# Three attention layers on one core: softmax reciprocals by way of DRAM instead of by TensorE in layers 1 and 2

## The chip, the cores and the metric

The kernel runs as one program on one core of a Trainium2 chip. Its engines are TensorE (PE in the profile; PEld is its weight load), VectorE (DVE), ScalarE (ACT), GpSimd (POOL) and SyncE (SP, which here only issues transfers). Each has its own instruction queue, worked off in order, and they meet at semaphores. The metric is the device time of a run in microseconds (us), lower is better. Three runs of the kernel before took 671.75, 671.82 and 676.46 us, median 671.82.

## The reference

The input x is 2 batches of 512 tokens of 128 numbers. A mixture of experts is added to it (layer "L0" of the reference, not touched here), and then three causal attention layers with 16 heads of 64 and one shared key and value head. What matters is this part, the same in each of the three:

```python
q = (xn @ Wq).reshape(b, n, HEADS, DIM_HEAD).transpose(0, 2, 1, 3)
k = jnp.concatenate([nk, k], axis=1)        # nk, nv: one "null" key and value ahead of the tokens
v = jnp.concatenate([nv, v], axis=1)
sim = jnp.einsum('bhid,bjd->bhij', q, k) * SCALE
sim = sim + attn_bias
sim = jnp.where(causal, neg, sim)
attn = jax.nn.softmax(sim, axis=-1)
out = jnp.einsum('bhij,bjd->bhid', attn, v)
out = out.transpose(0, 2, 1, 3).reshape(b, n, HEADS * DIM_HEAD)
return ln(out @ Wout, g_out)
```

The softmax is not normalised before it meets the values. The kernel computes exp(sim) times the values, and multiplies the result by one over the row's sum afterwards. That reciprocal is what the change is about.

## The kernel before

**Steps.** A layer is 8 steps; a step is 128 query rows of one batch (`STEPS = 8`, `Step(layer, c)`, numbered through all layers by `layer * STEPS + c`). Step c works on w = 128 * (c // 2 + 1) key columns, so steps 0 and 1 have w = 128, steps 2 and 3 have 256, 4 and 5 have 384, 6 and 7 have 512. Below, layers are 0, 1 and 2. Steps 0 to 3 are called narrow: two heads share one PSUM bank (a "lot" of two heads, line 128). Steps 4 to 7 are called wide: a lot is one head.

**One step, by head.** The loop over the 16 heads h is the clock of all engines. For each lot TensorE computes the scores (two matmuls, `keys,q_stack` and `keys,q_ones`), VectorE adds the bias and finds the maximum (line 1027, "logits"), ScalarE takes the exponential and the row's sum (line 692), TensorE transposes the result three heads later (line 1397, `T_LAG = 3`), ScalarE or VectorE copies it to SBUF (lines 706, 1036), and TensorE multiplies it by the values for four heads at once, five heads later (`probs_t,values`, `AV_LAG = 5`). Scores for lot i wait for the logits of lot i-2, since there are two score banks.

**Side work.** In between, every engine does the rest: the projection of the next step's queries and keys, and the end of the step before. Where each piece stands is a table of head numbers (lines 78 to 87), one for each engine and for wide and narrow, for example `project_output=10, keys_t=10` for TensorE. What is written first in `step()` comes first where two stand at one head: the end of the step before, then the next step's work.

**The reciprocals, before.** `reciprocals` (VectorE, at h = 11 for heads 0 to 7 and at h = 3 of the next step for heads 8 to 15) makes `r_denom`, one number for each of 128 rows and 8 heads, with rows on partitions. The result of the value product, `av_bank`, has rows on the free axis and (head, channel) on partitions. So GpSimd spreads each reciprocal over 64 columns (`r_b`, line 533), TensorE transposes four 128x128 tiles of that (line 1439), ScalarE copies the bank into `o_t` (line 683), and VectorE multiplies `av_bank` by it in place (`normalize`, line 1064). There are two such halves in each step. The weights of the null key, `null_w`, are transposed too (one TensorE transpose, line 1445, and one VectorE copy, line 1068). `project_output` then needs both halves of `o_t` and `null_wt`: 8 fp32 matmuls with `w_o` (each is two instructions in the trace) and one with `null_out`.

**The keys.** `split_keys` (VectorE, at h = 10 in wide steps and 5 in narrow ones) writes `k_split` for the next step; `keys_t` on TensorE (h = 10 wide, h = 8 narrow) waits for it, and VectorE then writes `keys` (line 1003).

## Time and profile before

| what | value |
|---|---|
| median of three runs | 671.82 us |
| the profiled execution: its time | 667.88 us |
| the profiled execution: span from first to last instruction | 666.1 us |
| PE busy | 611.9 us (92%) |
| DVE busy | 503.1 us (76%) |
| ACT busy | 465.4 us (70%) |
| POOL busy | 321.7 us (48%) |
| chain that ended last, by engine | PE 65%, DVE 13%, issue 10%, ACT 9% |
| mean granted TensorE clock | 0.986 |

The shares of busy time are means over stages that differ: the wide steps and the narrow ones have to be read apart. Ends of matmuls are modelled and overlap, so the distance between the starts of two groups says what a group costs, not its own length.

### The profile page before, as it was taken

How to read it: one execution, taken by the hardware profiler on the slowest of the kernel's cores; microseconds unless marked ns; L12 is line 12 of the kernel's file. 1: busy time of each engine (PE TensorE's matmuls, PEld its weight loads, DVE VectorE, ACT ScalarE, POOL GpSimd, SP SyncE). 2: the span in 40 equal slices, each digit the busy share in tenths (PEclk: the TensorE clock that was granted, in tenths of full speed). 3: DMA queues.
4: the chain of work that ended last, by engine and by line, in shares of the span. 5: the costliest groups of instructions: out<-in, count | busy, mean ns of one | idle time of the engine just before them, and what ended most of it. 6: DMA issues, size and time to landing. Idle time of an engine off the chain costs nothing.

```text
span 666.1 us, 13852 instructions
## 1 busy us (share of the span) xinstructions
PE 611.9 (92%) x4190; PEld 459.1 (69%) x4190; DVE 503.1 (76%) x1783; ACT 465.4 (70%) x1321; POOL 321.7 (48%) x388
## 2 busy tenths in 40 slices
PE   6988858899999999898999999999889899999996
PEld 3556636667777777666777777777666677777774
DVE  3664568887766868799888887777898888787763
ACT  1534557678778787678777868787677876877862
POOL 3332256354233244677576465362777656546200
PEclk7998979999999999999999999999999999999999
DMA  6810403999996000600000000000000000000000
GB/s 135 234 65 1 126 1 107 180 119 208 197 136 224 36 1 5 249 3 1 1 1 1 2 1 1 2 1 1 1 1 6 5 6 1 5 5 1 5 1 8
DMA packets 26920, 34.82 MB, mean 52 GB/s; under 512 B 4816, under 2 KB 15440, under 8 KB 26848
## 3 DMA queue, kind: packets, MB, share of 16 engines
q1 hardware_dynamic: 21424, 25.01, 11.7%
q10 hardware_dynamic: 5424, 8.93, 10.4%
q8 instruction: 35, 0.57, 0.3%
q14 instruction: 37, 0.30, 0.1%
HBM read 25.03 MB, written 8.91 MB: 51 GB/s over the span
## 4 chain that ended last, share of the span: by engine, by line
PE 65%; DVE 13%; issue 10%; ACT 9%; SPq 1%; DMA 1%; POOL 1%; DVEq 0%; POOLq 0%; ACTq 0%
PE bank L1213 51%; PE bank L1397 11%; ACT probs L692 3%; DVE probs L1027 3%; DVE denom L1051 2%; PE bank L1439 2%; ACT probs_t L706 1%; ACT q_stack L675 1%; DVE o_t L1064 1%; ACT o_t L683 1%; DVE probs_t L1036 1%; DMA bias<-in_sw_up 1%; ACT q_raw L666 1%; PE bank L1445 1%; DVE r_denom L1055 1%
## 5 line engine op out<-in xcount | busy, mean ns | idle before, releaser
L692 ACT ACTIVATE probs<-probs,neg_max 128x128 f32<-128x128 f32 (+3 forms) x384 | 215.4, 564 | 73.6 <-DVE neg_max L1027 71.8
L1027 DVE CUSTOM_DVE_ANT_0 probs<-bank,bias,neg_null 128x128 f32<-128x128 f32 (+3 forms) x384 | 202.7, 547 | 84.0 <-PE bank L1213 80.2
L1213 PE MATMUL bank<-keys,q_stack 128*128 128x128 f32 (+3 forms) x384 | 154.4, 414 | 1.6 <-issue 1.3
L706 ACT COPY probs_t<-bank 128x512 f32<-128x512 f32 (+2 forms) x216 | 111.1, 516 | 63.8 <-PE bank L1397 62.9
L1397 PE MATMUL bank<-ident,probs 128*128 128x128 f32 x960 | 152.6, 273 | 1.2 <-ACT probs_t L706 0.6
L1213 PE MATMUL bank<-probs_t,values 128*64 128x256 f32 x960 | 125.0, 390 | 14.1 <-DVE o_t L1064 10.9
L1397 PEld LDWEIGHTS bank<-ident,probs 128*128 128x128 f32 x960 | 116.2, 140 | 19.1 <-issue 2.0
L1213 PE MATMUL bank<-keys,q_ones 128*128 128x128 f32 (+3 forms) x384 | 119.5, 323 | 0.0
L1213 PEld LDWEIGHTS bank<-probs_t,values 128*64 128x64 f32 x960 | 61.2, 136 | 51.3 <-issue 22.3
L1213 PEld LDWEIGHTS bank<-keys,q_stack 128*128 128x128 f32 x384 | 73.8, 192 | 29.6 <-issue 24.6
L1213 PEld LDWEIGHTS bank<-keys,q_ones 128*128 128x128 f32 x384 | 73.6, 192 | 11.0 <-issue 11.0
L526 POOL CAST q_ones<-q_stack 64x512 fp32r<-64x512 f32 x96 | 56.3, 612 | 42.9 <-ACT q_stack L675 42.9
L692 ACT ACTIVATION_READ_ACCUMULATOR probs<-probs,neg_max 128x1 f32 x384 | 74.2, 193 | 0.0
L488 POOL TENSOR_TENSOR y_rstd<-y_var,rsqrt_power 128x1 f32<-128x1 f32 x24 | 14.2, 592 | 116.5 <-DVE y_var L1076 116.5
L533 POOL COPY r_b<-r_denom 128x512 f32<-128x512 f32 x48 | 29.3, 609 | 73.9 <-DVE null_w L1056 73.9
L1213 PE MATMUL bank<-ident_r,q_split 128*128 128x128 f32 x384 | 54.6, 280 | 7.0 <-DVE y_sb L1072 3.8
L498 POOL TENSOR_TENSOR r_norm<-sumsq,norm_power 128x8 f32<-128x8 f32 x32 | 53.2, 1664 | 16.2 <-DVE sumsq L966 15.8
L1213 PEld LDWEIGHTS bank<-ident_r,q_split 128*128 128x128 f32 x384 | 47.7, 191 | 14.1 <-issue 11.9
L675 ACT CAST q_stack<-bank 128x512 fp32r<-128x512 f32 x96 | 51.1, 582 | 5.6 <-PE bank L1213 5.5
L1213 PE MATMUL bank<-w_q,xn_t 128*128 128x512 f32 x96 | 51.2, 616 | 0.1
L1213 PE MATMUL bank<-w_o,o_t 128*128 128x128 f32 x384 | 47.7, 277 | 3.5 <-DVE null_wt L1068 3.5
L1213 PEld LDWEIGHTS bank<-w_o,o_t 128*128 128x128 f32 x384 | 44.7, 192 | 5.7 <-issue 4.2
(154 smaller groups left out, 897.0 us busy)
## 6 DMA issues: line engine op xcount, KB each, us to landing
rel_bias<-m_bias ACTq DMA_DIRECT2D x2, 4096.0 KB, 46.5
bias<-rel_bias SPq DMA_DIRECT2D x2, 4096.0 KB, 13.6
bias<-in_attn_bias SPq DMA_DIRECT2D x1, 4096.0 KB, 38.1
bias<-in_attn_bias SPq DMA_DIRECT2D x1, 3072.0 KB, 29.3
bias<-in_attn_bias SPq DMA_DIRECT2D x1, 2048.0 KB, 9.9
bias<-in_attn_bias SPq DMA_DIRECT2D x1, 1024.0 KB, 11.7
w_q<-in_w_q SPq DMA_DIRECT2D x1, 1024.0 KB, 5.3
x_res<-in_x SPq DMA_DIRECT2D x2, 256.0 KB, 6.9
```

The source lines that it names most:

```text
L488: pool.tensor_tensor(y_rstd[:], y_var[:], rsqrt_power[:, 0:1], ALU.pow).then_inc(y_rstd_ready, 1)
L498: pool.tensor_tensor(r_norm[:, a:b], sumsq[:, a:b], power, ALU.pow).then_inc(norm_ready, 1)
L526: pool.tensor_copy(q_ones[0:DH, b, hs, :], q_stack[0:DH, b, hs, :]).then_inc(q_ones_ready, 1)
L533: pool.tensor_copy(r_b[:, hs, :], r_denom[:, hs].unsqueeze(2).to_broadcast([P, HALF, DH])).then_inc(r_spread, 1)
L675: act.copy(q_stack[:, b, hs, :].rearrange("p h c -> p (h c)"), misc[g % 2][:]).then_inc(q_ready, 1)
L692: act.activation(probs[:, i % RING, cols], probs[:, i % RING, cols], ACT.Exp, bias=neg_max[:, s % BATCH, h:h + 1], scale=-1.0, accum_out=s ...
L706: act.copy(probs_t[:, i % T_RING, 0:n * w], probs_t_bank[i % 2][:, 0:n * w]).then_inc(copied_scalar, 1)
L1027: dve.tensor_tensor_reduce(probs[:, i % RING, cols], scores_ps[i % 2][:, cols], part[:, h, :], -1.0, neg_null[:, s % BATCH, h:h + 1], ALU. ...
L1051: link(dve.tensor_tensor(denom[:, hs], sums[:, b, hs], null_p[:, b, hs], ALU.add))
L1213: return pe.matmul(to, stationary, moving, start=start, stop=stop, skip_group_check=True)
L1397: ins = pe.transpose(probs_t_bank[i % 2][:, P * c:P * (c + 1)], probs[:, i % RING, P * c:P * (c + 1)], ident[:])
L1439: ins = pe.transpose(misc[half][:, P * c:P * (c + 1)], two, ident[:])
```

## The change

In steps 8 to 22 (all of layers 1 and 2 but the last step; `in_memory()`), the reciprocals take another way. VectorE writes them and the null weights into one small tile `r_null`, and turns 32 columns of it in 32x32 blocks (`dve.transpose`, 128x32) into `r_turned`. SyncE's queue writes that to DRAM as 32 rows of 128 (16 KB), waits for it, and reads it back twice: broadcast into the half of `o_t` (each row for 64 partitions, 256 KB), and the null weights into `null_wt` (8x128). GpSimd's spread, TensorE's nine transposes, ScalarE's two copies and VectorE's `null_wt` copy are gone in these steps. `normalize` moves from heads (6, 8) to (4, 9) in wide steps and from (7, 8) to (5, 10) in narrow ones, and `project_output` from head 10 to head 11. The stores of `out_x` on SyncE's queue stand between these transfers in layer 2. Layer 0 and the last step keep the way of before, with `r_null` in place of `r_denom` and `null_w`.

```diff
-                      project_output=10, keys_t=10, queries_t=(13, 14, 15, 15))
+                      project_output=(10, 11), keys_t=10, queries_t=(13, 14, 15, 15))
...
-                        project_output=10, keys_t=8, queries_t=(12, 13, 14, 15))
+                        project_output=(10, 11), keys_t=8, queries_t=(12, 13, 14, 15))
...
-VECTOR_AT_WIDE = dict(keys_values=2, normalize=(6, 8), query_squares=(4, 6), split_keys=10, null_weights_t=9, keys_t=10,
+VECTOR_AT_WIDE = dict(keys_values=2, normalize=((6, 8), (4, 9)), query_squares=(4, 6), split_keys=10, null_weights_t=9, keys_t=10,
...
-VECTOR_AT_NARROW = dict(keys_values=3, normalize=(7, 8), query_squares=(4, 6), split_keys=5, null_weights_t=8, keys_t=10,
+VECTOR_AT_NARROW = dict(keys_values=3, normalize=((7, 8), (5, 10)), query_squares=(4, 6), split_keys=5, null_weights_t=8, keys_t=10,
...
+    def in_memory(self):
+
+        return self.layer is not None and STEPS <= self.index() < LAYERS * STEPS - 1
...
+            def reciprocals_wide(n, half):
+
+                at_row = (n.index() % 2 * HALVES + half) * 32 * P
+                sp.wait_ge(r_turned_made, n.moved(half + 1))
+                sp.dma_start(bass.AP(r_rows, at_row, [[32, 4], [P, 32], [1, 32]]), r_turned[:, half, :]
+                             ).then_inc(r_rows_out, 16)
+                sp.wait_ge(r_rows_out, 16 * n.moved(half + 1))
+                sp.wait_ge(y_ps, n.count(1, 0))
+                sp.dma_start(o_t[:, 4 * half:4 * half + 4, :].rearrange("p k c -> p (k c)"),
+                             bass.AP(r_rows, at_row + RECIPROCALS_AT[half] % 4 * HALF * P,
+                                     [[4 * P, 2], [0, DH], [1, 4 * P]])
+                             ).then_inc(r_wide_in[half], 16)
+                sp.dma_start(null_wt[HALF * half:HALF * (half + 1), :],
+                             bass.AP(r_rows, at_row + (NULL_AT + half) % 4 * HALF * P, [[P, HALF], [1, P]])
+                             ).then_inc(null_wt_in, 16)
...
-                link(dve.reciprocal(r_denom[:, hs], denom[:, hs]))
-                dve.tensor_tensor(null_w[:, hs], null_p[:, b, hs], r_denom[:, hs], ALU.mult
-                                  ).then_inc(r_ready, 1)
+                if n.index() == 0:
+                    dve.wait_ge(r_null_clear, 1)
+                elif n.index() <= STEPS:
+                    dve.wait_ge(r_spread, n.wide(HALVES, half - 1))
+                    dve.wait_ge(null_wt_ps, n.wide(1, 0))
...
+                if n.index() > STEPS:
+                    dve.wait_ge(r_rows_out, 16 * n.moved(half - 1))
+                dve.transpose(r_turned[:, half, :], r_null[:, 4 * half:4 * half + 4, :].rearrange("p i h -> p (i h)")
+                              ).then_inc(r_turned_made, 1)
...
-                dve.wait_ge(r_wide_sb, n.count(HALVES, half + 1))
+                if n.in_memory():
+                    dve.wait_ge(r_wide_in[half], 16 * (n.index() - STEPS + 1))
+                else:
+                    dve.wait_ge(r_wide_sb, n.wide(HALVES, half + 1))
...
-                pe.wait_ge(null_wt_sb, n.count(1, 1))
+                if n.in_memory():
+                    pe.wait_ge(null_wt_in, 16 * n.moved(2))
+                    if Step(n.layer, n.c + 2).exists():
+                        pe.wait_ge(q_raw_sb, Step(n.layer, n.c + 2).count(2, 1))
+                else:
+                    pe.wait_ge(null_wt_sb, n.wide(1, 1))
...
-                        for half in at(h, places["r_wide"]):
-                            reciprocals_wide(before, half)
-                        if h == places["null_weights_t"]:
-                            null_weights_t(before)
-                        if h == places["project_output"]:
+                        if not before.in_memory():
+                            for half in at(h, places["r_wide"]):
+                                reciprocals_wide(before, half)
+                            if h == places["null_weights_t"]:
+                                null_weights_t(before)
+                        if h == places["project_output"][before.in_memory()]:
                             project_output(before)
```

TensorE's queue at heads 10 and 11 of a wide step (layer 1, step 7, w = 512), before (line 1213 is the helper of all matmuls, line 1397 the transposes of the exponentials):

```order
L1213 MATMUL bank0<-keys,q_stack 128x512
L1213 MATMUL bank0<-keys,q_ones 128x512
L1397 MATMUL bank3<-ident,probs 128x128 x4
L1213 MATMUL bank6<-w_o,o_t 128x128 x8
L1213 MATMUL bank6<-null_out,null_wt 128x128
L1213 MATMUL bank7<-ident_r,k_split 128x128 x2
L1213 MATMUL bank1<-keys,q_stack 128x512
L1213 MATMUL bank1<-keys,q_ones 128x512
L1397 MATMUL bank2<-ident,probs 128x128 x4
```

and the same place after the change (its helper is line 1280, the transposes line 1464):

```order
L1280 MATMUL bank0<-keys,q_stack 128x512
L1280 MATMUL bank0<-keys,q_ones 128x512
L1464 MATMUL bank3<-ident,probs 128x128 x4
L1280 MATMUL bank7<-ident_r,k_split 128x128 x2
L1280 MATMUL bank1<-keys,q_stack 128x512
L1280 MATMUL bank1<-keys,q_ones 128x512
L1464 MATMUL bank2<-ident,probs 128x128 x4
L1280 MATMUL bank6<-w_o,o_t 128x128 x8
L1280 MATMUL bank6<-null_out,null_wt 128x128
```

The output projection stood between the transposes of head 7 and `keys_t`. Now `keys_t` comes right behind these transposes, and the projection follows one head later.

VectorE's queue in the same step from the logits of head 9 to `k_split`, before:

```order
L1064 TENSOR_TENSOR o_t<-bank5,o_t 128x512
L1027 ISA probs,neg_max<-bank1,bias,neg_null 128x512
L1027 ISA neg_max 128x1
L1068 COPY null_wt<-bank6 16x128
L1027 ISA probs,neg_max<-bank0,bias,neg_null 128x512
L1027 ISA neg_max 128x1
L1036 COPY probs_t<-bank3 128x512
L973 COPY values<-kvn 128x64
L976 SCALAR_TENSOR_TENSOR k_n<-kvn,r_norm,k_factor 128x64
L983 CAST k_split<-k_n 128x128
L984 TENSOR_TENSOR k_split<-k_n,k_split 128x64
```

and after:

```order
L1079 ISA probs,neg_max<-bank1,bias,neg_null 128x512
L1079 ISA neg_max 128x1
L1131 TENSOR_TENSOR o_t<-bank5,o_t 128x512
L1079 ISA probs,neg_max<-bank0,bias,neg_null 128x512
L1079 ISA neg_max 128x1
L1088 COPY probs_t<-bank3 128x512
L1025 COPY values<-kvn 128x64
L1028 SCALAR_TENSOR_TENSOR k_n<-kvn,r_norm,k_factor 128x64
L1035 CAST k_split<-k_n 128x128
L1036 TENSOR_TENSOR k_split<-k_n,k_split 128x64
```

The multiplication of the second half (`o_t`) moved behind the logits of head 9, the `null_wt` copy is gone, and `k_split` is still made at head 10, behind that head's logits and a copy.

## Rows read from the trace of the kernel before

**Rows 1.** Windows by step: start and end, its length, busy us (instructions) per engine, PEclk.
```profile
374.00:400.60 26.60, 25.68 (x181) 19.71 (x180) 21.58 (x75) 20.25 (x58) 14.33 (x17) 1.00 0.00 1
...
429.40:459.70 30.30, 30.30 (x216) 22.88 (x214) 23.46 (x74) 23.32 (x58) 14.34 (x17) 1.00 0.01 1
...
481.40:499.60 18.20, 16.30 (x118) 12.26 (x117) 16.56 (x73) 14.00 (x53) 14.47 (x17) 1.00 0.01 1
...
624.40:651.00 26.60, 26.39 (x190) 19.68 (x188) 18.17 (x54) 20.38 (x51) 2.92 (x5) 1.00 0.02 4
```

**Rows 2.** Groups by line: engine, operation, tiles, count; busy us, mean ns; idle before.
```profile
L1439 PE MATMUL bank<-ident,r_b 128*128 128x128 f32 x192 | 28.2, 275 | 1.6 <-ACT q_raw L666 1.5
...
L683 ACT COPY o_t<-bank 128x512 f32<-128x512 f32 x48 | 26.6, 583 | 4.4 <-PE bank L1439 4.4
...
L1068 DVE COPY null_wt<-bank 16x128 f32<-16x128 f32 x24 | 6.6, 274 | 0.4
```

**Rows 3.** Timeline, PE, layer 2 step 4, w = 384: start, us, operation, [idle before].
```profile
556.99 0.52 PE L1397 MATMUL bank<-ident,probs 128*128 128x128 f32 x3
558.07 2.02 PE L1213 MATMUL bank<-w_o,o_t 128*128 128x128 f32 x16 [0.55 <-DVE null_wt L1068]
...
560.46 0.44 PE L1213 MATMUL bank<-ident_r,k_split 128*128 128x128 f32 x2
```

**Rows 4.** Timeline, DVE, the same step.
```profile
556.50 0.69 DVE L1064 TENSOR_TENSOR o_t<-bank,o_t 128x512 f32<-128x512 f32 x1 [0.47 <-ACT o_t L683]
...
558.85 0.84 DVE L973 COPY values<-kvn 128x64 f32<-128x64 f32 x1
...
560.18 0.23 DVE L984 TENSOR_TENSOR k_split<-k_n,k_split 128x64 fp32r<-128x64 f32 x1
```

**Rows 5.** Timeline, PE, layer 1 step 7, w = 512.
```profile
442.83 0.62 PE L1439 MATMUL bank<-ident,r_b 128*128 128x128 f32 x4
443.20 0.47 PE L1213 MATMUL bank<-keys,q_stack 128*128 128x512 f32 x1
...
447.63 0.60 PE L1397 MATMUL bank<-ident,probs 128*128 128x128 f32 x4
...
450.58 0.44 PE L1213 MATMUL bank<-ident_r,k_split 128*128 128x128 f32 x2
```

**Rows 6.** Timeline, DVE, the same step.
```profile
441.70 0.75 DVE L1027 CUSTOM_DVE_ANT_0 probs<-bank,bias,neg_null 128x512 f32<-128x512 f32 x1 [1.44 <-PE bank L1213]
...
449.93 0.23 DVE L984 TENSOR_TENSOR k_split<-k_n,k_split 128x64 fp32r<-128x64 f32 x1
```

**Rows 7.** Timeline, PE, layer 2 step 2, w = 256 (narrow).
```profile
509.93 1.08 PE L1213 MATMUL bank<-probs_t,values 128*64 128x256 f32 x8 [1.13 <-DVE o_t L1064]
...
512.21 1.95 PE L1213 MATMUL bank<-w_o,o_t 128*128 128x128 f32 x16
...
514.50 0.39 PE L1213 MATMUL bank<-keys,q_stack 128*128 128x256 f32 x1
```

**Rows 8.** Timeline, DVE, the same narrow step.
```profile
502.97 0.17 DVE L1056 TENSOR_TENSOR null_w<-null_p,r_denom 128x8 f32<-128x8 f32 x1
...
514.29 1.28 DVE L1051 TENSOR_TENSOR denom<-sums,null_p 128x8 f32<-128x8 f32 x1
...
515.96 0.48 DVE L1027 CUSTOM_DVE_ANT_0 probs<-bank,bias,neg_null 128x256 f32<-128x256 f32 x1
```

**Rows 9.** Timeline, POOL, the same narrow step.
```profile
514.26 1.28 POOL L514 TENSOR_TENSOR q_split<-q_n,q_split 128x512 fp32r<-128x512 f32 x1
```

**Rows 10.** Waits: who waited for whom, us in total, times, longest.
```profile
PE bank L1213 <- ACT q_stack L675: 3.3, 7, 1.4
```

**Rows 11.** DMA issues: tensors, queue, count, KB each, median us to landing.
```profile
x_res<-in_x SPq DMA_DIRECT2D x2, 256.0 KB, 6.9
out_x<-x_res SPq DMA_DIRECT2D x8, 64.0 KB, 1.6
...
masks<-in_masks SPq DMA_DIRECT2D x2, 128.0 KB, 4.3
```

More of the change, by code:

```diff
@@ L69 @@
 POOL_CONSTS = 4
+RECIPROCALS_AT = (0, 5)
+NULL_AT = 3
 ATTN_LOADS = 16 * 5
@@ L115, in normed, with index, wide, moved @@
         return self.count(per_step, k) - STEPS * per_step
+    def in_memory(self):
+        return self.layer is not None and STEPS <= self.index() < LAYERS * STEPS - 1
+    def index(self):
+        return self.layer * STEPS + self.c
+    def wide(self, per_step, k):
+        return min(self.index(), STEPS) * per_step + k
+    def moved(self, k):
+        return (self.index() - STEPS) * HALVES + k
     def exists(self):
@@ L438, in _ @@
                              ).then_inc(out_done, 16)
+            for layer in range(1, LAYERS):
+                for s in range(STEPS):
+                    for half in range(HALVES):
+                        if Step(layer, s).in_memory():
+                            reciprocals_wide(Step(layer, s), half)
+                        if layer == LAYERS - 1 and half == 0 and s >= 1:
+                            output(s - 1)
+            output(STEPS - 1)
             sp.wait_ge(out_done, 16 * STEPS)
@@ L545, in step @@
                 m, after = Step(layer, s + 1), Step(layer, s + 2)
-                if s >= 1:
+                if s >= 1 and not Step(layer, s - 1).in_memory():
                     spread_reciprocals(Step(layer, s - 1), 1)
@@ L559, in step @@
                 pairs = lot(lots_of(s)[0])[1] == 2
-                if not pairs:
+                through_dram = Step(layer, s).in_memory()
+                if not pairs and not through_dram:
                     spread_reciprocals(Step(layer, s), 0)
@@ L564, in step @@
                         queries_ones(m, g)
-                if pairs:
+                if pairs and not through_dram:
                     spread_reciprocals(Step(layer, s), 0)
@@ L678, in reciprocals_wide @@
             def reciprocals_wide(n, half):
-                act.wait_ge(r_wide_ps, n.count(HALVES, half + 1))
-                if n.layer * STEPS + n.c >= 1:
+                act.wait_ge(r_wide_ps, n.wide(HALVES, half + 1))
+                if n.index() >= 1:
                     act.wait_ge(y_ps, n.count(1, 0))
@@ L1145, in step @@
                     if layer * STEPS + s >= 1:
-                        for half in at(h, places["normalize"]):
+                        for half in at(h, places["normalize"][before.in_memory()]):
                             normalize(before, half)
@@ L1165, in step @@
                     if s >= 1:
-                        if h == places["null_weights_t"]:
+                        if h == places["null_weights_t"] and not before.in_memory():
                             null_weights_t(before)
```

51 lines of the change are left out of this document (32 added, 19 removed).

## The prediction

> **What bounds the kernel now.** I read the windows by step first, since the change acts in layers 1 and 2 only and the mean over the whole run hides two kinds of step. In a wide step TensorE is the bound: 30.30 us busy of 30.30 at w = 512, 25.68 of 26.60 at w = 384 [rows 1]. In a narrow step nothing is alone: VectorE has 16.56 of 18.20 us and TensorE 16.30 [rows 1], and each stalls for the other at places that can be named. So I then read the timelines of one step of each width, engine by engine, around the places that the change moves. The granted clock is 1.00 in all of these windows, so it is left at that.
>
> The end of a step (step n) is worked off inside step n+1. Steps 8 to 22 change, so the steps in which something is different are layer 1 steps 1 to 7 and layer 2 steps 0 to 7: 7 narrow ones, 4 with w = 384, 4 with w = 512. The last of these (layer 2 step 7) prepares no next step, so it has no `keys_t`: 3 with w = 512 and keys, 1 without.
>
> **Removed from TensorE.** Each step loses eight transposes of `r_b` and one of `null_w`. Four of them cost the distance to what is issued behind them, 443.20 - 442.83 = 0.37 us [rows 5], not four times the 275 ns of one [rows 2]. With the ninth that is about 0.9 us a step. In a wide step it is on the path, in a narrow one beside other work. At w = 384 TensorE also stood 0.55 us before the projection, for the `null_wt` copy [rows 3]; that goes too.
>
> **Removed elsewhere.** ScalarE loses two copies of 583 ns a step, VectorE a copy of 274 ns [rows 2] and the wait of 0.47 us for ScalarE's copy [rows 4]. GpSimd loses two spreads, which nobody waits for long; counted as nothing.
>
> **Moved: the projection goes behind `keys_t`.** This is the term that decides. `keys_t` waits for `k_split`, which VectorE makes at head 10. At w = 384 the transposes of head 7 start at 556.99 and take 0.52, so TensorE is free at 557.5; `k_split` is ready at 560.18 + 0.23 = 560.4, and `keys_t` starts at 560.46 [rows 3, 4]. The 2.9 us between were filled by the projection. At w = 512 it is 447.63 + 0.60 = 448.2 against 449.93 + 0.23 = 450.2, and `keys_t` at 450.58 [rows 5, 6]: 2.0 us, all filled. After the change the projection stands one head later, nothing fills the gap, and the score matmuls queued behind `keys_t` wait too.
> How long is the new wait? At w = 512 TensorE arrives 0.9 us earlier, 447.3. VectorE has slack to follow (it stood 1.44 us for TensorE [rows 6]), but the multiplication of the second half (0.69 us [rows 4]) now stands between the logits of heads 9 and 10, where there was none. Adding the pieces behind the scores of head 9 I get `k_split` at about 449.6. Wait: 2.3 us. At w = 384 TensorE arrives at about 556.3 and `k_split` at about 558.5, because the 0.47 us wait, the 0.27 us copy, and the long 0.84 us `values` copy [rows 4] are gone or shorter: 2.2 us. Bounds for both: 1.8 us, which is what VectorE needs behind the scores of head 10 alone, and 2.9 us, the gap of before.
> Net at w = 512: -0.9 + 2.3 = +1.4 us. At w = 384: -0.9 - 0.55 + 2.2 = +0.8, of which some 0.5 is given back where TensorE now waits for ScalarE's `q_stack` (3.3 us in 7 places [rows 10]): +0.3 us. Without keys: -0.9.
>
> **Narrow steps.** Here `keys_t` stays at head 8 and `k_split` is made at head 5, so that wait does not arise. The first multiplication, moved to head 5, ends the stall of 1.13 us that TensorE had before the value product [rows 7]. But the second one now stands behind the logits of heads 10 and 11, directly ahead of the projection. Counting VectorE's queue forward (one multiplication 0.69 earlier, the copy of 0.27 and the waits gone, a turn added at head 3) the projection can start at about 512.1, where it started at 512.21 [rows 7]. The scores behind it then stay at 514.50, ready at about 515.2. VectorE, which was late for them (logits at 515.96 [rows 8], after a `denom` of 1.28 us), is now early. So a narrow step gains 0.3 to 0.8 us; I take 0.5.
> That `denom` of 1.28 us for 8 columns starts with GpSimd's `q_split` of 1.28 us and ends with it [rows 8, 9]. The Trainium skill ("SBUF — State Buffer", section "Who interferes with whom") says why: a VectorE instruction with two SBUF inputs waits for the whole of a GpSimd instruction that reads SBUF. By that rule moving VectorE's work by half a microsecond can free or catch an instruction anywhere. The trace agrees with it in this place, and it would shift a step by up to 1.28 us either way.
>
> **Added.** VectorE turns 128x32 twice a step. The trace has no such operation. The nearest rows are 0.17 us for 128x8 and 0.23 us for 128x64 [rows 4, 8]; the bounds are these and 0.69 us for 128x512; I take 0.25 with its link. It is in the narrow sum already; in wide steps VectorE has slack.
> SyncE's queue: write, wait, read, for the second half from head 3 to the multiplication. In the step of w = 256 that is from 502.97 + 0.17 = 503.1 to about 511.3, 8 us; at w = 128 seven sixteenths of 18.20 us [rows 1], also 8; in wide steps about 10. The price: at least two times 1.6 us, at most two times 6.9, which was in the crowded start [rows 11]. I take 1.6 for the write, which runs alone as `out_x` did, and 4.3 for the broadcast, with 0.5 for issue and signals: 6.4 us, under 8. The first half has from head 11 to head 4 or 5. The wait for the projection of the step before (`y_ps`) comes at head 11 too and leaves over half of that. So the transfers cost nothing; their cover is seven heads of other work.
> The Trainium skill ("SBUF — State Buffer", "The DMA setup-cost knee") has about 2 us fixed plus the bytes at 436 GB/s. By it the round trip would be an estimated 4.6 us, hidden as well.
>
> **The sum.** 4 x 0.3 + 3 x 1.4 - 0.9 - 7 x 0.5 = 1.2 + 4.2 - 0.9 - 3.5 = +1.0 us. The profiled execution took 667.88 us, 4 us less than the median of the runs, 671.82; the change is added to the median: 672.8 us.
>
> **The rivals.**
> *The relief outweighs the new wait (faster).* For it: TensorE loses both the stall of 1.13 us and 0.9 us of transposes in a narrow step, and ScalarE 1.17 us. If the projection is not held by the second multiplication, a narrow step gains 1.6 us, and if `k_split` comes as early as it can (wait 1.8), the wide ones give 4 x (-0.2) + 3 x 0.9 - 0.9 = +1. Sum: -11.2 + 1 = -10, 662 us. Against it: by the order of VectorE's queue the projection is held. Chance 0.27.
> *The wait at `keys_t` is the full gap and is never given back (slower).* TensorE then stands 2.9 us in each of 7 wide steps: 4 x (2.9 - 0.9 - 0.55) + 3 x (2.9 - 0.9) - 0.9 = +10.9, with no gain in the narrow steps: 683 us. It decides from about 2.7 us. For it: 2.9 us is what the rows of w = 384 show before the change. Chance 0.14.
> *The transfer is late (slower).* It decides from 8 us for the round trip. At 10 us VectorE would stand 2 us before the second multiplication in 7 narrow steps, and TensorE behind it: +14, 687 us. Against it: the queue is otherwise empty there, and `out_x` landed in 1.6 us. Chance 0.09.
> *No change beyond 1%,* the forecast: 0.50.
>
> **How the numbers follow.** 1%, 6.7 us, is about what can be told from no change here. The forecast's own range, by its bounds (wait 1.8 to 2.6, narrow 0.2 to 0.9), is 666 to 679. The range reaches from there into both sides: 661 to 683. Faster 0.27, same 0.50, slower 0.23.
>
> **What would show it.** (1) A wait of TensorE at `ident_r,k_split` on `k_split` of about 2.2 us in 7 wide steps; if it is under 1 us, the term that decides is wrong. (2) No wait of VectorE on a DMA before `o_t`, and landings of about 1.6 and 4 us. (3) Windows: w = 512 steps longer by 1.4 us, the last wide one and the narrow ones shorter by 0.9 and 0.5. (4) In narrow steps TensorE waits for `o_t` before the projection, no longer before the value product. (5) A turn of about 0.2 us. The prediction is wrong if the narrow steps move by over 1 us or the wide ones by over 2.5 us.

## The result, and the profile after

The changed kernel takes 742.58 us (median of 4 runs, 741.11 to 746.05) against 671.79 us for the kernel before on the same chip: a ratio of 1.109, 95% interval 1.104 to 1.114. It is slower by 71 us. The forecast was 672.8 us with a range of 661 to 683. Three of the kernels below run in two groups, some 11 to 15 us apart with the same code; for them both times are given, and no ratio.

The head of the changed kernel's page: busy time of each engine, and the granted clock in 40 slices.

```profile
span 739.4 us, 13552 instructions
...
PE 650.1 (88%) x4055; PEld 489.3 (66%) x4055; DVE 498.1 (67%) x1798; ACT 453.2 (61%) x1291; POOL 303.6 (41%) x359
...
PEclk8999788999999997898798899998757998989999
```

TensorE executes 135 instructions fewer than before (4190) and is busy for 38.2 us more (611.9 before). The other half of the loss is idle time: 739.4 - 650.1 = 89.3 us, where it was 666.1 - 611.9 = 54.2. Fewer instructions that take longer mean a lower clock, and the row PEclk shows it: digits of 5 to 8 stand among the nines all through the second half, where the kernel before has nines alone.

The waits of the changed kernel (who waited for whom: us in total, times, longest) name two places at which TensorE stands, and one at which VectorE does:

```profile
PE bank L1280 <- DVE o_t L1131: 30.7, 9, 4.8
PE bank L1280 <- DVE k_split L1036: 26.3, 7, 4.9
DVE o_t L1131 <- DMA o_t<-r_rows: 23.4, 14, 3.2
```

The last row is the one that must not be there if the round trip is hidden. The chain of waits of the changed kernel (the first row is the share of the span by engine, then start, length and work) goes through the transfers, and gives both halves of the round trip in layer 1's step with w = 128:

```profile
PE 60%; DMA 18%; DVE 11%; issue 6%; ACT 4%; POOL 1%; SPq 0%; POOLq 0%; DVEq 0%; ACTq 0%
...
295.19 1.97 DMA r_rows<-r_turned
297.17 7.79 DMA o_t<-r_rows
```

DMA holds 18% of the chain; 13 such broadcasts of 7.0 to 7.9 us, 7.5 in the mean, lie on it. In the one shown the write takes 1.97 us and the broadcast 7.79: 9.8 us with nothing else, where 8 us of cover were there. The timeline of VectorE and TensorE at the end of that transfer, and the windows over it:

```profile
294.95 0.21 DVE L1120 STREAM_TRANSPOSE r_turned<-r_null 128x32 f32<-128x32 f32 x1
...
304.98 0.69 DVE L1131 TENSOR_TENSOR o_t<-bank,o_t 128x512 f32<-128x512 f32 x1 [2.52 <-DMA o_t<-r_rows]
...
305.73 0.50 PEld L1280 LDWEIGHTS bank<-w_o,o_t 128*128 128x128 f32 x2 [4.32 <-DVE o_t L1131]
```

```profile
299.00:301.00 2.00, 1.84 (x16) 1.21 (x15) 1.92 (x10) 1.94 (x8) 1.87 (x2) 1.00 0.15 51
301.00:303.00 2.00, 0.65 (x6) 0.41 (x5) 1.46 (x10) 1.66 (x9) 1.88 (x3) 1.00 0.13 50
303.00:305.00 2.00, 0.00 (x0) 0.00 (x0) 0.02 (x1) 0.09 (x1) 1.92 (x2) 0.53 0.08 31
```

Two things are to be seen (the columns are those of [rows 1], with the DMA share and GB/s at the end). The broadcast moves 50 GB/s at a DMA share of 0.13 to 0.15; 2 of 16 engines would be 0.125. And once VectorE has stood 2.52 us for the transfer, TensorE has stood over 4, and the granted clock is 0.53 in the mean of the window ahead of its work: nearly all of it at the lower level, 1.2 GHz.

A wide step (layer 1, w = 384) of the changed kernel. VectorE and TensorE around the key transposes, then the granted clock:

```profile
380.44 0.49 PE L1464 MATMUL bank<-ident,probs 128*128 128x128 f32 x3
...
382.37 0.69 DVE L1131 TENSOR_TENSOR o_t<-bank,o_t 128x512 f32<-128x512 f32 x1 [1.78 <-DMA o_t<-r_rows]
...
385.77 0.69 PE L1280 MATMUL bank<-ident_r,k_split 128*128 128x128 f32 x2 [4.84 <-DVE k_split L1036]
...
387.64 3.62 PE L1280 MATMUL bank<-w_o,o_t 128*128 128x128 f32 x16
```

```profile
384.00:385.00 1.00, 0.00 (x0) 0.00 (x0) 1.00 (x3) 0.33 (x2) 0.95 (x1) 1.00 0.00 0
385.00:386.00 1.00, 0.23 (x1) 0.23 (x2) 0.65 (x4) 0.00 (x0) 0.00 (x0) 0.52 0.00 0
388.00:389.00 1.00, 1.00 (x7) 1.00 (x6) 0.57 (x3) 0.97 (x3) 0.00 (x0) 0.50 0.00 0
391.00:392.00 1.00, 1.00 (x5) 0.59 (x3) 0.00 (x0) 0.00 (x0) 0.00 (x0) 0.57 0.00 0
392.00:393.00 1.00, 1.00 (x7) 0.79 (x9) 0.88 (x5) 0.10 (x1) 0.00 (x0) 1.00 0.00 0
```

TensorE has nothing from 380.93 to 385.77. When k_split arrives, its clock is at half, and stays there for some 6 us of full work: the projection takes 3.62 us where it took 2.02 [rows 3].

By step, layer 1 with w = 256 (step 2), w = 384 (step 4) and w = 512 (step 6), and layer 2 with w = 128 (step 1), the changed kernel:

```profile
315.16:340.00 24.84, 20.76 (x128) 15.61 (x127) 17.62 (x74) 14.67 (x48) 13.27 (x15) 0.86 0.08 28
367.30:398.70 31.40, 26.56 (x165) 20.90 (x164) 21.94 (x76) 19.22 (x56) 13.15 (x15) 0.89 0.05 19
429.90:462.60 32.70, 29.86 (x193) 22.42 (x192) 23.60 (x76) 22.25 (x56) 13.20 (x15) 0.95 0.06 19
...
523.30:550.40 27.10, 22.15 (x107) 17.12 (x107) 15.17 (x74) 12.88 (x49) 13.19 (x15) 0.69 0.06 22
```

The last of these answers to 18.20 us at a granted clock of 1.00 in [rows 1]. The lengths of all steps, from one addition to the residual (`x_res`, line 1083 before, 1150 after) to the next, from the trace of each kernel; the names of the others are those of the experiments below:

| steps | before | after | two loads | both mended | filled waits | quick and early |
|---|---|---|---|---|---|---|
| 7 narrow (w = 128, 256) | 144.4 | 184.9 | 152.3 | 143.6 | 168.6 | 132.9 |
| 4 wide of layer 1 | 112.0 | 129.0 | 125.1 | 108.5 | 123.3 | 109.9 |
| 2 wide of layer 2 (w = 384) | 52.7 | 62.3 | 60.8 | 51.6 | 57.2 | 51.6 |

Of the 73.3 us between the two spans 40.5 lie in the narrow steps, 26.6 in these six wide ones, 3.5 in the end behind them, and 2.8 ahead of the stretch that the change touches (it begins at 289.3 us, before at 286.5). These 2.8 us are not the change's: they lie in layer 0's step with w = 256, whose work is the same in both kernels, and whose clock was lower in this run. First the kernel before, then the changed one:

```profile
111.28:133.65 22.37, 18.68 (x139) 14.77 (x138) 18.88 (x66) 15.42 (x48) 10.82 (x14) 1.00 1.01 217
...
110.70:135.86 25.16, 21.47 (x139) 16.95 (x138) 18.93 (x66) 15.43 (x48) 10.82 (x14) 0.86 1.02 206
```

Each column of the table comes from the trace of one run.

### The profile page after: what moved, and what is told of

It reads as the page before. It is cut to its first block, busy times and chain, and to the rows that moved or that the text cites. A ratio compares the mean times of both kernels' runs of the same rounds, so it can differ in the third digit from the quotient of the medians.

```text
span 739.4 us, 13552 instructions
## 1 busy us (share of the span) xinstructions
PE 650.1 (88%) x4055; PEld 489.3 (66%) x4055; DVE 498.1 (67%) x1798; ACT 453.2 (61%) x1291; POOL 303.6 (41%) x359
## 4 chain that ended last, share of the span: by engine, by line
PE 60%; DMA 18%; DVE 11%; issue 6%; ACT 4%; POOL 1%; SPq 0%; POOLq 0%; DVEq 0%; ACTq 0%
PE bank L1280 49%; DMA o_t<-r_rows 13%; PE bank L1464 9%; DMA r_rows<-r_turned 3%; DVE probs L1079 2%; ACT probs L743 1%; DVE probs_t L1088 1%; DMA x_res<-in_x 1%; DVE o_t L1131 1%; ACT probs_t L757 1%; DVE r_null L1111 1%; PE bank L1400 1%; DVE r_null L1112 1%; PE bank L1506 0%; DVE denom L1103 0%
## 5 line engine op out<-in xcount | busy, mean ns | idle before, releaser
L1280 PE MATMUL bank<-keys,q_stack 128*128 128x128 f32 (+3 forms) x384 | 162.5, 433 | 1.1 <-issue 0.5
L1464 PE MATMUL bank<-ident,probs 128*128 128x128 f32 x960 | 160.3, 283 | 0.9 <-ACT probs_t L757 0.6
L1280 PE MATMUL bank<-probs_t,values 128*64 128x256 f32 x960 | 131.4, 405 | 7.0 <-DVE o_t L1131 4.3
L1280 PE MATMUL bank<-keys,q_ones 128*128 128x128 f32 (+3 forms) x384 | 126.4, 339 | 0.0
L1280 PEld LDWEIGHTS bank<-keys,q_stack 128*128 128x128 f32 x384 | 79.4, 207 | 34.2 <-issue 26.3
L1280 PE MATMUL bank<-w_o,o_t 128*128 128x128 f32 x384 | 69.0, 355 | 27.7 <-DVE o_t L1131 26.4
L1280 PEld LDWEIGHTS bank<-keys,q_ones 128*128 128x128 f32 x384 | 79.1, 206 | 11.3 <-issue 11.3
L1280 PEld LDWEIGHTS bank<-w_o,o_t 128*128 128x128 f32 x384 | 65.8, 266 | 30.3 <-DVE o_t L1131 29.7
L537 POOL TENSOR_TENSOR y_rstd<-y_var,rsqrt_power 128x1 f32<-128x1 f32 x24 | 14.2, 592 | 171.8 <-DVE y_var L1143 171.8
L1280 PE MATMUL bank<-ident_r,q_split 128*128 128x128 f32 x384 | 60.2, 299 | 2.9 <-ACT q_stack L726 1.6
L1131 DVE TENSOR_TENSOR o_t<-bank,o_t 128x512 f32<-128x512 f32 x48 | 33.0, 689 | 31.7 <-DMA o_t<-r_rows 23.4
```

The costliest lines, as they stand in the source:

```text
L537: pool.tensor_tensor(y_rstd[:], y_var[:], rsqrt_power[:, 0:1], ALU.pow).then_inc(y_rstd_ready, 1)
L1131: dve.tensor_tensor(four, av_bank[half][:], four, ALU.mult).then_inc(o_ready, 1)
L1280: return pe.matmul(to, stationary, moving, start=start, stop=stop, skip_group_check=True)
L1464: ins = pe.transpose(probs_t_bank[i % 2][:, P * c:P * (c + 1)], probs[:, i % RING, P * c:P * (c + 1)], ident[:])
```

## The experiments

The theory: two faults, each worth tens of microseconds, and a third effect that multiplies both. (A) The broadcast has a source whose outer dimension is 2 and runs on 2 DMA engines, so that it lands late. (B) TensorE's projection stands behind the key transposes, which have to wait for VectorE. (C) Behind each such idle time of TensorE the granted clock is at its lower level for microseconds. The rivals: one of the two alone carries the loss, or the clock only colours what is waiting anyway.

### Two loads in place of one (A alone mended)

```diff
-                sp.dma_start(o_t[:, ...], bass.AP(r_rows, at_row + ..., [[4 * P, 2], [0, DH], [1, 4 * P]])
-                             ).then_inc(r_wide_in[half], 16)
+                for i in range(2):
+                    sp.dma_start(o_t[DH * i:DH * (i + 1), ...], bass.AP(r_rows, at_row + ... + 4 * P * i,
+                                 [[0, DH], [1, 4 * P]])).then_inc(r_wide_in[half], 16)
...
-                    dve.wait_ge(r_wide_in[half], 16 * (n.index() - STEPS + 1))
+                    dve.wait_ge(r_wide_in[half], 32 * (n.index() - STEPS + 1))
```

> The changed kernel, with the broadcast of each half of o_t as two transfers of 64 partitions (source: one row of 512 numbers repeated 64 times) in place of one of 128 partitions whose source has the outer dimension 2. Theory A (the broadcast is slow because it sits on about 2 of 16 DMA engines: it took 7.7 us, with a DMA share of 0.13 to 0.15): it lands in about 3 us, VectorE no longer waits for a DMA before o_t, the clock stays near 0.98, and the time is near what the prediction's sum gave, 668 to 685 us. Theory B (the projection's place behind keys_t is what costs): TensorE still stands some 3.8 us for k_split in 7 wide steps and the time stays over 705 us.

Measured: 704.0 us in the median of four runs, three of them from 703.7 to 704.6 and one at 688.6; the kernel before took 671.6. The trace is of the run of 703.7. The DMA issues (count, KB each, median us to landing) and the waits:

```profile
o_t<-r_rows SPq DMA_DIRECT2D x60, 128.0 KB, 2.9
...
PE bank L1281 <- DVE k_split L1037: 23.9, 7, 4.3
PE bank L1281 <- DVE o_t L1132: 16.3, 9, 3.2
```

The same bytes land after 2.9 us, VectorE no longer waits for a transfer, and 39 us are back by the median, 54 by the quickest run. The waits for k_split stay, 3.4 us each. (A) is real: mending it alone gives back 39 to 54 of the 71 us.

### Key transposes behind the projection (B alone mended)

```diff
 TENSOR_AT_WIDE = dict(...,
-                      project_output=(10, 11), keys_t=10, ...)
+                      project_output=(10, 11), keys_t=(10, 11), ...)
...
-                    if h == places["keys_t"]:
+                    if h == places["keys_t"][before is not None and before.in_memory()]:
```

VectorE's keys_t goes to head 11 in the same way.

> The changed kernel, with keys_t of TensorE and VectorE at head 11, behind the projection, in the wide steps that use the way through DRAM; the slow broadcast stays. Theory B: the 26 us of waits for k_split go, and with them half of the loss, 700 us or less. Theory A: the wait moves to the projection, which needs the same late o_t, and most of the loss stays, in the narrow steps all of it: 720 to 740 us.

Measured: 705.1 us (700.5 to 710.7), ratio to the kernel before 1.047, interval 1.038 to 1.056. The waits:

```profile
PE bank L1280 <- DVE o_t L1131: 35.0, 13, 4.4
DVE o_t L1131 <- DMA o_t<-r_rows: 21.2, 13, 2.7
```

The waits for k_split are gone, those for o_t grow a little. 742.6 - 705.1 = 37.5 us are back, so (B) is real too.

### Both mended

The two edits above, together.

> Both edits together: the quick broadcast and keys_t behind the projection. Theory A with the order as a second, small term: 655 to 668 us, faster than the kernel before, and 5 to 15 us under the run with the two loads alone. If the two loads alone already give this time, the order costs nothing. If neither edit helps, a third cause is at work (the way through DRAM itself): over 690 us.

Measured: 663.3 us (660.5 to 667.0), ratio 0.985, interval 0.977 to 0.993: 1.5% faster than the kernel before. With one load the order costs 37.5 us, and with the order mended the single load costs 705.1 - 663.3 = 41.8. The other two differences use the kernel with two loads: by its median of 704.0 the order costs 40.7 us and the single load 38.6, by its quickest run, 688.6, they are 25.3 and 54.0. So each fault costs at least 25 us whichever way the other stands; that they simply add up is not shown. How much of it is the clock alone can be seen in layer 1's step with w = 128, whose code is the same in the kernel with two loads and in the one with both mended, in this order:

```profile
289.86:312.61 22.75, 20.66 (x115) 15.72 (x115) 14.89 (x75) 14.01 (x53) 13.09 (x15) 0.78 0.10 29
...
286.76:304.66 17.90, 15.48 (x108) 11.38 (x108) 14.85 (x74) 13.01 (x51) 13.21 (x15) 1.00 0.14 42
```

The narrow steps have the same code in both, and yet 8.7 us of the difference between the two traces lie in them.

### The order alone, in the kernel before

```diff
-                      project_output=10, keys_t=10, ...)
+                      project_output=(10, 11), keys_t=10, ...)
...
-                        if h == places["project_output"]:
+                        if h == places["project_output"][before.layer * STEPS + before.c >= STEPS]:
```

The first line is TensorE's table of the wide steps; in the narrow ones the projection stays at head 10.

> The kernel before, with nothing but the projection moved from head 10 to head 11 in the wide steps from layer 1 step 1 on, so that keys_t stands ahead of it. It prices the order alone, without any DRAM. The prediction's term for the new wait, 2.2 us in 7 places, less what is given back: +6 to +14 us. If the clock falls after each such wait: up to +30 us. If VectorE runs ahead far enough: no change.

Measured: 694.3 us (693.3, 694.2 and 694.4), ratio 1.030, interval 1.020 to 1.041. A fourth run took 1180.8 us, at a mean granted clock of 1.00; it left no trace, is not in the ratio, and its cause is open. TensorE is busy for 624.3 us, 12.4 more than before, with the same instructions. The wait, and a step of layer 1 with w = 384, then one of layer 2:

```profile
PE bank L1213 <- DVE k_split L984: 17.7, 7, 2.9
```

```profile
350.50:379.90 29.40, 25.97 (x172) 20.35 (x171) 22.19 (x74) 19.50 (x56) 14.88 (x18) 0.94 0.01 1
...
590.30:618.70 28.40, 25.40 (x181) 19.53 (x180) 21.64 (x74) 20.54 (x58) 14.33 (x17) 1.00 0.01 3
```

17.7 / 7 is 2.5 us a step in the mean, 2.94 in the four steps with w = 384 and 1.97 in the three with w = 512: the gaps of 2.9 and 2.0 us that the prediction read before the change. What the wait does to a step depends on whether the clock falls with it: the second row's step is 1.8 us longer than the 26.6 us of before, at a clock of 1.00; the first is 3.1 us longer than 26.3, at 0.94. So at full clock 1.1 of the 2.94 us are given back: TensorE's waits for `null_wt` fall from 3.5 us in 5 places to 1.3 in one, and those for `q_stack` from 3.3 in 7 places to 2.0 in 3.

### The long waits filled with idle matmuls

```diff
             def keys_t(m, before):
+                if before is not None and before.in_memory() and lot(lots_of(before.c + 1)[0])[1] == 1:
+                    for _ in range(40):
+                        mm(misc[1][:, 0:P], ident_r[:], ident_r[:])
                 pe.wait_ge(k_split_ready, m.count(1, 1))
```

In five of the seven narrow steps the same 40 stand ahead of the projection's wait for o_ready, into misc[0]; the two with w = 128 and c = 1 have none.

> The changed kernel, with idle work for TensorE in the places where it waited longest: 40 matmuls of the identity against itself (128 columns each) ahead of the wait for k_split in the wide steps and ahead of the wait for o_t in the narrow ones, from the step that follows layer 1's first on. Their results are overwritten and nothing of the output depends on them. Theory (the lower granted clock behind each long idle time of TensorE is a cost of its own, beside the wait): the waits themselves stay (some 57 us at the two places), but the granted clock stays near 1.00 behind them, the mean rises from 0.90 to over 0.95, the key transposes and the projection behind the wait are back at their 2.0 us instead of 3.6, and the time falls from 742 to about 705 (by the 38 us that TensorE's busy time grew). Rival (the time is set by the chain transfer, VectorE, k_split, and a faster TensorE behind the wait only waits again): 735 to 745, whatever the clock shows.

Measured: 713.5 us (710.2 to 716.2), ratio to the kernel before 1.067, interval 1.061 to 1.073. It computes what the changed kernel computes, with 480 instructions more, and is 29 us faster. VectorE's wait for the transfer is unchanged. The wait row, and the step of layer 1 with w = 384:

```profile
DVE o_t L1132 <- DMA o_t<-r_rows: 23.4, 14, 3.1
```

```profile
356.85:385.11 28.26, 27.77 (x203) 22.52 (x202) 21.50 (x75) 18.99 (x55) 13.17 (x15) 1.00 0.07 24
```

The step takes 28.3 us where the changed kernel's took 31.4: the clock is 1.00 through it, in place of 0.89. So (C) is a cost of its own, and some 29 of the 71 us came back; I had expected 37. The rival, that a faster TensorE would only wait again, is out. The 29 us are not an exact price of the clock. The two narrow steps without filling still ran at 0.74 and 0.76, and some 3 us of the 29 lie ahead of the change, in layer 0. And the forty matmuls take 4.66 us, longer than the waits of 2.5 to 3.1 us at w = 512, so there next to nothing came back: in the step below TensorE is busy throughout, and it takes 32.4 us where the changed kernel's took 32.7 at 0.95.

```profile
414.09:446.49 32.40, 32.40 (x233) 25.38 (x232) 23.69 (x76) 22.29 (x56) 13.20 (x15) 1.00 0.06 20
```

### One load of the same size with another source

```diff
-                                     [[4 * P, 2], [0, DH], [1, 4 * P]])
+                                     [[0, P], [1, 4 * P]])
```

> The changed kernel with one thing altered: the broadcast reads the same 512 reciprocals for all 128 partitions (outer dimension 128 of step 0) in place of one row for the first 64 partitions and another for the last 64 (outer dimension 2). It is still one transfer of 256 KB; the odd heads are multiplied by the even heads' reciprocals, so that part of the computation is changed. Theory (the shape of the source, with an outer dimension of 2, kept the transfer on about 2 of the 16 DMA engines): it lands within 3 to 4.5 us, its DMA share is several times 0.14, VectorE's wait for it is gone, and the time is that of the kernel with two loads, 689 to 704. Rival (256 KB from one place in DRAM takes so long whatever its shape, and the two loads were quick because there were two): it lands after 7 to 8 us as before, and the time is 742.

All 128 partitions get one row, so the odd heads are multiplied by the even heads' reciprocals and the output is another one; the work and its order are those of the changed kernel. Measured: 704.0 us in the median, three runs from 703.5 to 704.8 and one at 689.2. The DMA issues, and the windows over the transfer (last columns: DMA share, GB/s):

```profile
o_t<-r_rows SPq DMA_DIRECT2D x30, 256.0 KB, 3.1
```

```profile
298.40:299.40 1.00, 1.00 (x10) 0.85 (x8) 0.96 (x4) 0.68 (x3) 1.00 (x1) 1.00 0.72 146
299.40:300.40 1.00, 0.84 (x8) 0.55 (x8) 0.97 (x7) 1.00 (x4) 0.92 (x2) 1.00 0.46 131
```

256 KB in one transfer land after 3.1 us in place of 7.0 to 7.9, at a DMA share of 0.72 in place of 0.15. Neither the size nor the number of transfers was it, but the source's outer dimension: 2 in the change, 128 here, 64 in the two loads. By the Trainium skill ("DMA: Bandwidth & Descriptors", section "Why a DMA increments its semaphore by 16 and not by 1") a transfer uses k of the 16 engines, where k is the largest number up to 16 that divides the slowest dimension of both its patterns, so 2 in the changed kernel; the trace agrees, with its 0.13 to 0.15. With the 436 GB/s and the 2 us of the Trainium skill ("SBUF — State Buffer", section "The DMA setup-cost knee"), and 2 of 16 engines, the broadcast would be an estimated 4.8 + 2 = 6.8 us, and the trace has 7.0 to 7.9.

### The order mended by place: quick and early

```diff
-                      project_output=(10, 11), keys_t=10, ...)
+                      project_output=(10, 10), keys_t=10, ...)
-VECTOR_AT_WIDE = dict(keys_values=2, normalize=((6, 8), (4, 9)), ...
+VECTOR_AT_WIDE = dict(keys_values=2, normalize=((6, 8), (4, 8)), ...
-VECTOR_AT_NARROW = dict(keys_values=3, normalize=((7, 8), (5, 10)), ...
+VECTOR_AT_NARROW = dict(keys_values=3, normalize=((7, 8), (5, 9)), ...
```
The two loads are in it too; the first line is TensorE's table of the wide steps.

> Two loads of 64 partitions, and the second half's multiplication a head sooner, since the transfer now allows it: wide steps at heads 4 and 8 with the projection back at head 10, ahead of the key transposes in the queue as in the kernel before; narrow steps at heads 5 and 9 with the projection at 11. Theory (the cost was the late broadcast and the projection behind the keys, and nothing else of the change): no wait of TensorE for k_split at the key transposes, none of VectorE for a transfer, granted clock 0.98 or more, and a time below the 663 us of the kernel with both repairs, 645 to 662. Rival (the multiplication a head sooner meets a transfer that has not landed, or delays the values' and keys' work of VectorE in the wide steps): 663 to 680, with a new wait of VectorE for a transfer at head 8 or of the projection for k_split's place.

Measured: 653.6 us (652.1 to 659.0), ratio to the kernel before 0.978, interval 0.972 to 0.983. It beats both kernels, and is the quickest measured, though the next one comes within 2 us, inside the spread of both. Its head, a wide step and a narrow one (w = 384 and w = 256):

```profile
span 650.1 us, 13582 instructions
...
PE 598.6 (92%) x4055; PEld 446.5 (69%) x4055; DVE 503.6 (77%) x1798; ACT 451.4 (69%) x1291; POOL 303.6 (47%) x359
```

```profile
342.70:367.70 25.00, 23.82 (x164) 18.26 (x162) 22.39 (x76) 18.50 (x54) 13.18 (x15) 1.00 0.07 24
...
490.50:509.40 18.90, 18.12 (x131) 13.88 (x130) 17.73 (x73) 15.17 (x49) 13.11 (x15) 1.00 0.12 34
```

TensorE is busy for 13.3 us less than in the kernel before, which is the 0.9 us a step that the prediction put down for the nine transposes, in 15 steps (13.5). The narrow step takes 18.9 us where the kernel before takes 21.2: the seven of them gain 11.5 us. The wide steps gain less than their 0.9 us each, 2.1 us in layer 1's four, and TensorE now waits 5.6 us for k_split in 7 places, which it did not before. The round trip, 1.97 + 2.9 us, fits under a multiplication one head sooner: VectorE waits for no transfer.

### Both mended, and the narrow multiplication at head 9

```diff
-VECTOR_AT_NARROW = dict(keys_values=3, normalize=((7, 8), (5, 10)), ...
+VECTOR_AT_NARROW = dict(keys_values=3, normalize=((7, 8), (5, 9)), ...
```

> The kernel with two loads and with the key transposes behind the projection (663.3 us), and VectorE's second multiplication at head 9 in place of 10 in the narrow steps. In that kernel TensorE still waited 16 us at 9 places for o_t. Theory: those waits shrink to some 4 us, and with the clock behind them the time falls by 12 to 18 us, to 645 to 651. Rival (what VectorE waited for there was ScalarE's copy of the value product, 8.3 us at 9 places, and putting the multiplication a head sooner only makes VectorE wait longer): 660 to 670.

Measured: 655.6 us (650.6 to 658.3), ratio 0.978, interval 0.973 to 0.984. The waits for o_t fall from 16.0 us to 5.9, and the gain over the kernel with both mended is 7.7 us, less than the 12 to 18 expected. The time lies between the theory's 645 to 651 us and the rival's 660 to 670: the waits shrink about as the theory had it (to some 4 us), and VectorE still waits 8.4 us for ScalarE's copy, as it did; why the time gains less was not found.

### Filled waits with the order as the only fault

The two kernels of (B), each with idle matmuls ahead of the wait for k_split only, sized to it:

```diff
+FILL_KEYS = 32
...
+                    for _ in range(FILL_KEYS):
+                        mm(misc[1][:, 0:P], ident_r[:], ident_r[:])
                 pe.wait_ge(k_split_ready, m.count(1, 1))
```

That is for the kernel with two loads; for the kernel before with the order alone FILL_KEYS is 23.

> The changed kernel with two loads (704 us, granted clock 0.935, TensorE 627.6 us busy), and 32 matmuls of the identity against itself ahead of the wait for k_split in the 7 wide steps. What is left of the change's cost in it is the order alone, now without long idle times. Theory (about half of what the order costs is the granted clock behind the wait, the other half the wait itself): of the 41 us between 704 and the kernel with both repairs (663) some 20 come back, time 680 to 688, granted clock 0.97 or more. Rival A (it is the clock alone, as the projection would have filled only about its own 2 us): 665 to 672. Rival B (the wait alone): 700 to 706.

Measured: 689.6 us in the median, three runs from 689.1 to 690.5 and one at 678.3. Against the same kernel without the filling 14 us are back by the medians (704.0), 10 by the quickest runs (688.6). Expected were some 20. The traces say 10 as well: the seven wide steps with keys, where the filling stands, take 218.8 us without it and 208.9 with it. In the profiled run, the one of 678.3, the narrow steps are at full clock and take 140.7 us, 3.7 less than before the change; with two loads alone they took 152.3 in its trace, though nothing was filled there.

> The kernel before with the projection behind the key transposes in the wide steps (694.3 us, granted clock 0.964, TensorE 12.4 us busier than before the change, waits for k_split of 17.7 us in 7 places), and 23 matmuls of the identity against itself ahead of that wait. Theory: the wait of about 2.5 us a step stays, the clock behind it does not fall, and the time falls by some 12 us, to 680 to 684: about 10 us over the kernel before, which is what the wait term of the prediction (2.2 us a step in 7 steps, less what is given back) amounts to. Rival (the wait is all of it): 692 to 696.

Measured: 688.8 us (685.5 to 693.4), ratio 1.021, interval 1.013 to 1.029: 5.5 us under the unfilled kernel, where 12 were expected, and so between the theory's 680 to 684 and the rival's 692 to 696. The trace is of the run of 693.4. Its steps tell a part of why. First one of layer 1 with w = 384, then one of layer 2; and last a narrow one of layer 1, whose code and place are those of the kernel before:

```profile
358.90:386.70 27.80, 26.84 (x195) 21.38 (x194) 22.25 (x74) 19.59 (x56) 14.91 (x18) 1.00 0.01 1
...
590.10:618.50 28.40, 27.91 (x204) 22.14 (x203) 21.64 (x74) 20.53 (x58) 14.35 (x17) 1.00 0.01 3
```

```profile
290.70:313.70 23.00, 20.42 (x120) 15.62 (x119) 17.82 (x74) 14.76 (x54) 14.34 (x17) 0.80 0.01 2
```

Where the clock had fallen (29.4 us at 0.94), filling gives back 1.6 us; where it had not (28.4 at 1.00), it gives back nothing. The rest of this step's loss, 27.8 - 26.3 = 1.5 us, is the wait itself. Over the seven wide steps with keys the order costs 22.5 us unfilled and 14.3 filled, so 8.2 us of it was the clock in these traces (the filling, too, outlasts the wait at w = 512). And two narrow steps that nothing was changed in ran at 0.80 and 0.90, and were 7 us longer together than before, which takes most of the 8.2 back in this run. What lowered the clock there was not found, and the run of the median was not profiled.

## Why the prediction was wrong

**What bounds the kernel, and "the granted clock is 1.00 in all of these windows, so it is left at that".** This step failed: it puts the clock at nothing. In those windows TensorE was nearly always at work (25.7 to 30.3 us of 26.6 to 30.3 in the wide steps); the prediction then priced idle times of 2 to 3 us, one after another, at their own length. The runs show what can come with one: 4.8 us idle, then half clock for some 6 us of work; 2.9 us idle in the kernel with the order alone, and a mean over the step of 0.94. Filling the waits, without shortening one, gave 29 of the 71 us back. The Trainium skill ("TensorE: Matmul & The Clock Gate", section "HAM oscillation — how this bites in real kernels") tells of a kernel whose matmuls start at the lower clock behind every wait for a DMA; the trace agrees, with the 0.53 from 303 to 305 us, at the end of TensorE's wait behind the transfer.

**The term of the broadcast.** The write was put at 1.6 us and takes 1.97. The broadcast was put at 4.3 us, from the row of `masks` [rows 11], and takes 7.8. With the 0.5 us for issue the round trip was 6.4 us against 8 us of cover; it is 9.8. This is the other step that failed, the price of the broadcast by bytes: it was taken from rows of transfers of similar size, and the shape of the source, [4P, 2], [0, 64], [1, 4P], which was in the diff, was not asked about. The estimate of 4.6 us from the Trainium skill's setup cost was worked out from the bytes alone, too. The bounds of 3.2 to 13.8 us held the value.

**The third rival, the late transfer, was the mechanism, with chance 0.09 and too small a price.** It said 10 us of round trip, 2 us of VectorE's time in 7 narrow steps, 14 us. The round trip is 9.8 us and VectorE's stalls in the seven narrow steps are 14.2 us, 2.0 each, as the rival had them. But the narrow steps lost 40.5 us, 5.8 each, and not 2: TensorE waits 3.8 us in the mean of them for o_t (4.1 in the step shown, where VectorE stands for 2.5), and then works at a lower clock, 0.69 to 0.93 over these steps. The rival also left out the wide steps, where the prediction gave the transfer about 10 us of cover; the stall of 1.78 us at 382.37 stands ahead of k_split and lengthens the other wait.

**The wait at the key transposes, the term "that decides".** It was mis-sized. In the changed kernel it is 26.3 / 7 = 3.8 us and not 2.2 to 2.3, in part because VectorE has been held by the transfer. But with two loads, where VectorE waits for none, it is still 3.4: 3.9 at w = 384 and 2.8 at w = 512, and the first lies over the upper bound of 2.9. The prediction let the `values` copy of 0.84 us be gone or shorter; it takes up to 1.05 there, and in all four steps with w = 384 the last k_split takes 1.31 us in place of 0.23. The working also has TensorE at 556.3 us where 557.5 - 0.9 is 556.6. What the order alone costs at full clock was about right: 1.8 us at w = 384, 2.3 at w = 512 (31.06 in place of 28.81), where the prediction's terms for it are 2.2 - 0.5 = 1.7 and 2.3. At w = 384 that is luck: the wait was longer there, 2.94, and more was given back, 1.1. What was missing is the lowered clock: with the order alone, a step in which it fell is 3.1 to 4.4 us longer, its wait included. The second rival, which let the wait count in full, came to 683 us; it has the same missing term.

**TensorE's removed transposes.** 0.9 us a step, right as work: 13.3 us less busy time in the kernel that is otherwise undisturbed. As time gained in a wide step it is 0.5 in layer 1, by the table: (112.0 - 109.9) / 4.

**Narrow steps.** A gain of 0.5 us each was predicted, behind a hidden transfer. That is what the kernel with two loads and filled waits has: (144.4 - 140.7) / 7 = 0.53. In the changed kernel itself the transfer covers it. The first rival's 1.6 us, "if the projection is not held by the second multiplication", is what the multiplication a head sooner brings: 11.5 / 7 = 1.64.

**What would show it, point by point.** (1) The wait for k_split is in 7 wide steps, as said, at 3.8 us and not 2.2. (2) VectorE waits for the transfer 14 times; the broadcast lands after 7.0 to 7.9 us and not 4. (3) The windows moved by +5.1 us (w = 384) and by +3.9 (w = 512, step 6), and by +2.0 to +8.9 in the narrow ones. (4) TensorE waits for o_t before the projection, as said, for a cause that was not said. (5) The turn takes 0.21 us; 0.25 was taken.

## What to carry to other kernels

Price a DMA by its access pattern first and by its bytes second: the transfer whose outer dimension was 2 ran at a DMA share of 0.15 at most, and two transfers with an outer dimension of 64 took 2.9 us where it took 7.0 to 7.9. A wait added to a TensorE that is hardly ever idle is to be priced with the slower work that can come behind it, and a profile that shows full clock before a change says nothing against that. Before moving work off the critical engine, ask what its old place was filling: here the projection filled the time until the keys were ready. With it left in that place, the broadcast as two loads and the multiplications a head sooner, the way through DRAM is 2.2% faster than the kernel before; as it stood it was 10.9% slower.

## What was unexpected of the hardware

- The granted clock did not fall at once when TensorE stopped: it is still 1.00 in the idle microsecond from 384, after three idle ones, and 0.52 in the next, in which the matmuls come back; in the wait that ends at 305.73 it is at 0.53 while TensorE is idle. What is slow is the work behind the wait, which in a list of waits is nowhere to be seen.
- Whether a shorter wait brings the lower clock differs from step to step of the same kernel: with the order alone, waits of 2.94 us in each of the four steps with w = 384 came with 0.94, 0.94, 0.89 and 1.00. And steps with the same code ran at different clocks from one kernel to the next: layer 0's at 1.00 and 0.86, layer 1's with w = 128 at 0.78 and 1.00 (both shown above). What decides it was not found, and it sets how closely any cost here can be told.
- VectorE's k_split, 0.23 us in [rows 6], took 1.31 us in all four wide steps with w = 384 of the kernel with two loads. It starts with a q_split of GpSimd and ends within 0.1 us of it, as `denom` did in [rows 8, 9]. The prediction had this shift of up to 1.28 us as something that could come; here it came in the place where TensorE was waiting:

```profile
370.58 1.26 POOL L564 TENSOR_TENSOR q_split<-q_n,q_split 128x512 fp32r<-128x512 f32 x1
370.61 1.31 DVE L1037 TENSOR_TENSOR k_split<-k_n,k_split 128x64 fp32r<-128x64 f32 x1
...
371.97 0.69 PE L1281 MATMUL bank<-ident_r,k_split 128*128 128x128 f32 x2 [4.33 <-DVE k_split L1037]
```
